# Table sums of the first layer and the ends of all layers rebuilt as pipelines over batches

### What is the reference?

```python
# edge_index = (src, dst), E = 400000; x (12500, 64)
def L0(edge_index, edge_type, x, rel, att_w, att_b, W, b):
    att = sigmoid(concat(x[src], rel[edge_type]) @ att_w + att_b)
    return tanh(segment_sum(att * x[dst], src) @ W.T + b)
def L1(x, src, dst, W, b):
    agg = segment_sum(x[src], dst); deg = segment_sum(1, dst)
    return where(deg > 0, agg, x) @ W.T + b
def L2(x, edge_index, w):   return segment_sum(x[src] * w, dst)
def L3(x, edge_index, w, w2): return segment_sum(x[src] * (w2 * w), dst)
x = layernorm(x + L0(...)); x = layernorm(x + L1(...))
x = layernorm(x + L2(...)); x = layernorm(x + L3(...))
```

### Which lines change?

The table sums become a pipeline: GpSimd adds the three tables (two additions for each batch), DVE adds `acc` and weights both halves in one instruction, and buffers for the later steps are doubled; bias b0 enters as a row of ones in `zT`, and the layer norm of a batch is run in the same loop, two to four steps behind. At l = 0 a node's own row and the missing bias are added to `acc` ahead of the one product with W1, whose bias is a 65th row; the degrees go through HBM (`deg_d`) to be laid out by tiles. At l = 1 and 2 the turning back is a PE transpose where it was a product with the identity. In all layers the centring takes the mean's scale in the same instruction, and square root, reciprocal, scaling and store are done for each of four slices as soon as its batches are finished. `acc` is zeroed in pieces.

```diff
-SLICES = [(0, 32), (32, 64), (64, 84), (84, T)]
+SLICES = [(0, 28), (28, 56), (56, 84), (84, T)]
+ACC_CLEARS = [(0, 8), (8, 12), (12, NB)]
...
-        zb = arena[:, 4702:4702 + BT_ * F]
-        hb = arena[:, 5150:5150 + BT_ * F]
+        zb = [arena[:, at:at + BT_ * F] for at in (4702, 7390)]
+        hb = [arena[:, at:at + BT_ * F] for at in (5150, 7838)]
+        zT = [arena[0:F + 1, at:at + BN] for at in (3806, 6494)]
...
+                if b == 11:
+                    store(0, 0)
...
+                    if l == 1:
+                        sp.dma_start(deg_d, acc[F:F + 1, 0:NP]).then_inc(row_w, 16)
+                        sp.wait_ge(row_w, 48)
+                        sp.dma_start(degs, deg_d.rearrange("o (t p) -> (o t) p", p=P)).then_inc(row_l, 16)
...
+            def clear_acc(lo, hi):
+                pool.memset(acc[0:F + 1, lo * BN:hi * BN], 0.0).then_inc(acc_zero, 1)
+            for b in range(NB):
+                first, second, third = (stage[b % 2][:, k * BN:(k + 1) * BN] for k in range(NTAB))
+                pool.wait_ge(tb_in[b % 2], (b // 2 + 1) * (16 * NTAB))
+                pool.tensor_tensor(first, first, second, ALU.add).then_inc(tab_sum, 1)
+                pool.wait_ge(tab_sum, 2 * b + 1)
+                pool.tensor_tensor(first, first, third, ALU.add).then_inc(tab_sum, 1)
+                if b == 0:
+                    pool.memset(mem[:, DENSE_AT:AR], 0.0).then_inc(dense_zero, 1)
+                if b == 1:
+                    pool.memset(mem[:, STAGED:LISTS_AT], 0.0).then_inc(dense_zero, 1)
+                if b >= 2:
+                    pool.wait_ge(sum_done, b - 1)
+                    clear_acc(b - 2, b - 1)
             pool.wait_ge(sum_done, NB)
-            pool.memset(mem[:, DENSE_AT:AR], 0.0).then_inc(dense_zero, 1)
-            pool.memset(mem[:, AR + T * F:LISTS_AT], 0.0).then_inc(dense_zero, 1)
+            clear_acc(NB - 2, NB)
+            pool.memset(mem[:, AR + T * F:STAGED], 0.0).then_inc(dense_zero, 1)
             for l in range(3):
-                if l == 0:
-                    pool.wait_ge(var_done, NB)
-                else:
-                    pool.wait_ge(o_done[l - 1], NB)
-                pool.memset(acc[0:F + 1, 0:NP], 0.0).then_inc(acc_zero, 1)
+                if l:
+                    for lo, hi in ACC_CLEARS:
+                        pool.wait_ge(o_done[l - 1], hi)
+                        clear_acc(lo, hi)
...
+            def turned_sums(b):
                 act.wait_ge(zt_ps[0], b + 1)
-                act.copy(zT[0], ps_T).then_inc(zt_sb[0], 1)
-                act.wait_ge(hb_done, b + 1)
-                act.activation(hb, hb, ACT.Tanh).then_inc(th_done, 1)
+                if b >= 2:
+                    act.wait_ge(b_done, b - 1)
+                act.copy(zT[b % 2][0:F, :], ps_T[b % 2][0:F, :]).then_inc(zt_sb, 1)
+            def tanh(b):
+                act.wait_ge(b_done, b + 1)
+                if b >= 2:
+                    act.wait_ge(y_done, b - 1)
+                act.activation(hb[b % 2], ps_B[b % 2], ACT.Tanh).then_inc(th_done, 1)
...
-            def root(k):
-                act.wait_ge(var_done, (k + 1) * NB)
-                act.activation(stat[:, T:2 * T], stat[:, T:2 * T], ACT.Sqrt, bias=epsc[:, 0:1],
-                               scale=1.0 / F).then_inc(sd_done, 1)
-            for b in range(NB):
-                square(0, b)
-            root(0)
+            def roots(k, b):
+                for lo, hi in SLICES:
+                    if b == hi // BT_ - 1:
+                        act.wait_ge(var_done, k * NB + b + 1)
+                        act.activation(stat[:, T + lo:T + hi], stat[:, T + lo:T + hi], ACT.Sqrt, bias=epsc[:, 0:1],
+                                       scale=1.0 / F).then_inc(sd_done, 1)
+            for step in range(NB + 4):
+                if step < NB:
+                    turned_sums(step)
+                if 0 <= step - 1 < NB:
+                    tanh(step - 1)
+                if 0 <= step - 2 < NB:
+                    square(0, step - 2)
+                roots(0, step - 4)
...
+            def turn_sums(b):
+                pe.wait_ge(z_done[0], b + 1)
+                if b >= 2:
+                    pe.wait_ge(zt_sb, b - 1)
                 for k in range(BT_):
-                    last = pe.transpose(ps_T[:, k * P:(k + 1) * P], zb[:, k * F:(k + 1) * F], ident[:, :])
-                last.then_inc(zt_ps[l], 1)
-                pe.wait_ge(zt_sb[l], b + 1)
+                    last = pe.transpose(ps_T[b % 2][0:F, k * P:(k + 1) * P], zb[b % 2][:, k * F:(k + 1) * F], ident[:, :])
+                last.then_inc(zt_ps[0], 1)
+            def times_w0(b):
+                pe.wait_ge(zt_sb, b + 1)
+                if b >= 2:
+                    pe.wait_ge(th_done, b - 1)
                 for k in range(BT_):
-                    last = pe.matmul(to[:, k * F:(k + 1) * F], zT[l][:, k * P:(k + 1) * P], wT,
+                    last = pe.matmul(ps_B[b % 2][:, k * F:(k + 1) * F], zT[b % 2][:, k * P:(k + 1) * P], w0T[:, :],
                                      start=True, stop=True)
-                last.then_inc(b_done[l], 1)
-            for b in range(NB):
-                zpath(0, b, w0T[:, :], ps_B[0])
+                last.then_inc(b_done, 1)
+            for b in range(NB + 1):
+                if b < NB:
+                    turn_sums(b)
+                if b:
+                    times_w0(b - 1)
...
-                def sums_out(b, l=l, M=M, rhs=rhs):
+                def sums_out(b, l=l):
+                    if b >= 2:
+                        pe.wait_ge(o_used[l], b - 1)
+                    for k in range(BT_):
+                        at = acc[0:F, (b * BT_ + k) * P:(b * BT_ + k + 1) * P]
+                        last = pe.transpose(ps_O[b % 2][:, k * F:(k + 1) * F], at, ident[0:F, 0:F])
+                    last.then_inc(o_done[l], 1)
+                def turn_own(b):
+                    pe.wait_ge(z_done[1], b + 1)
+                    if b >= 2:
+                        pe.wait_ge(own_add, b - 1)
+                    for k in range(BT_):
+                        last = pe.transpose(ps_T[b % 2][:, k * P:(k + 1) * P], own[b % 2][:, k * XW:(k + 1) * XW], ident[:, :])
+                    last.then_inc(zt_ps[1], 1)
+                def times_w1(b, l=l):
+                    pe.wait_ge(own_add, b + 1)
                     if b >= 2:
                         pe.wait_ge(o_used[l], b - 1)
                     for k in range(BT_):
                         t = b * BT_ + k
-                        last = pe.matmul(ps_O[b % 2][:, k * M:(k + 1) * M], acc[0:M, t * P:(t + 1) * P], rhs,
+                        last = pe.matmul(ps_O[b % 2][:, k * F:(k + 1) * F], acc[0:F + 1, t * P:(t + 1) * P], w1T[:, :],
                                          start=True, stop=True)
                     last.then_inc(o_done[l], 1)
-                for b in range(NB + 1):
-                    if b < NB:
+                if l == 0:
+                    pe.wait_ge(row_l, 48)
+                    pe.transpose(ps_dg, degs, ident[0:T, 0:T]).then_inc(deg_ps, 1)
+                    for b in range(NB + 1):
+                        if b < NB:
+                            turn_own(b)
+                        if b:
+                            times_w1(b - 1)
+                else:
+                    for b in range(NB):
                         sums_out(b)
-                    if l == 0 and b:
-                        c = b - 1
-                        pe.wait_ge(z_done[1], c + 1)
-                        if c:
-                            pe.wait_ge(zt_sb[1], c)
-                        for k in range(BT_):
-                            last = pe.transpose(ps_T[:, k * P:(k + 1) * P], own[c % 2][:, k * F:(k + 1) * F],
-                                                ident[:, :])
-                        last.then_inc(zt_ps[1], 1)
-                        pe.wait_ge(zt_sb[1], c + 1)
-                        if c >= 2:
-                            pe.wait_ge(yl_done, c - 1)
-                        for k in range(BT_):
-                            last = pe.matmul(ps_B[c % 2][:, k * F:(k + 1) * F], zT[1][:, k * P:(k + 1) * P],
-                                             w1T[0:F, 0:F], start=True, stop=True)
-                        last.then_inc(b_done[1], 1)
...
+            def table_sum(b):
+                v.wait_ge(tab_sum, 2 * (b + 1))
+                if b:
+                    v.wait_ge(z_done[0], b)
+                v.tensor_tensor(tsum, stage[b % 2][:, 0:BN], acc[:, b * BN:(b + 1) * BN], ALU.add).then_inc(sum_done, 1)
                 v.wait_ge(sum_done, b + 1)
-                link(v.tensor_tensor(tsum, tsum, acc[:, b * BN:(b + 1) * BN], ALU.add))
-                tv = tsum.rearrange("p (j f) -> p j f", f=2 * F)
-                for t in range(2):
-                    v.tensor_tensor(tv[:, :, t * F:(t + 1) * F], tv[:, :, t * F:(t + 1) * F],
```

(170 more changed lines are left out.)

27 lines of the change are left out of this document (11 added, 16 removed).

### What did one profiled run look like?

How to read it: one execution, slowest core, us unless ns; L and a number is a source line. 1 busy time by engine, 2 the same in 40 slices (tenths; PEclk the granted TensorE clock), 3 DMA queues, 4 the chain that set the end, 5 groups by cost and what they waited for, 6 DMA issues and landing times. The chain is left out here.

```text
span 11341.4 us, 169992 instructions
## 1 busy us (share of the span) xinstructions
PE 8140.4 (72%) x50598; PEld 5841.4 (52%) x50599; DVE 7676.4 (68%) x18686; ACT 5286.9 (47%) x11630; POOL 8397.3 (74%) x7474
## 2 busy tenths in 40 slices
PE   3777777767777744555656679888888698888887
PEld 2545555555555532444545555555545555555445
DVE  6776666666665538866666559877776598777765
ACT  2644444434333314443333338765544387655442
POOL 4888888888888845777777737777777577777775
PEclk6756666666666656777787869999999799999997
DMA  5343333333333331111111111111111111111111
GB/s 146 37 48 39 38 37 38 38 38 39 38 39 38 39 71 45 29 29 29 29 29 28 27 28 30 30 29 29 29 28 27 35 30 29 30 29 29 28 27 32
DMA packets 690515, 416.79 MB, mean 37 GB/s; under 512 B 488171, under 2 KB 599947, under 8 KB 688344
## 3 DMA queue, kind: packets, MB, share of 16 engines
q0 software_dynamic: 479520, 263.96, 17.9%
q1 hardware_dynamic: 209208, 141.70, 4.7%
q10 hardware_dynamic: 880, 0.23, 0.0%
HBM read 294.68 MB, written 110.67 MB: 36 GB/s over the span
## 5 line engine op out<-in xcount | busy, mean ns | idle before, releaser
L744 POOL DMA_INDIRECT mem<-xt,mem x5325 | 5042.0, 947 | 1680.6 <-issue 1619.7
L681 POOL DMA_INDIRECT table<-mem,idx x2125 | 3305.8, 1556 | 741.9 <-issue 636.6
L1048 PE MATMUL ps<-mem 128*128 128x392 f32 (+5 forms) x6750 | 2707.5, 518 | 224.0 <-DVE mem L1561 106.5
L1561 DVE TENSOR_SCALAR mem<-ps,mem 128x392 f32<-128x392 f32 (+5 forms) x4050 | 2459.2, 627 | 0.0
L1575 DVE TENSOR_TENSOR mem<-mem,ps 128x392 f32 (+2 forms) x3150 | 1805.4, 573 | 851.3 <-PE ps L1048 631.3
L867 ACT ACTIVATE mem<-iota_f,mem 128x128 f32<-128x128 f32 x4050 | 1272.4, 390 | 2242.8 <-PE ps L1048 2231.8
L1081 PE MATMUL ps<-mem 128*64 128x64 f32 (+1 forms) x10650 | 954.8, 243 | 1468.0 <-DMA mem<-xt,mem 1467.3
L1060 PEld LDWEIGHTS ps<-mem,xs 128*64 128x64 f32 (+1 forms) x16464 | 1606.1, 152 | 495.9 <-issue 461.2
L1081 PEld LDWEIGHTS ps<-mem 128*64 128x64 f32 (+1 forms) x10650 | 800.0, 153 | 1958.9 <-DMA mem<-xt,mem 1864.4
L1060 PE MATMUL ps<-mem,xs 128*64 128x94 f32 (+1 forms) x16464 | 1758.6, 265 | 4.5 <-DVE acc L1581 4.5
L1048 PEld LDWEIGHTS ps<-mem 128*128 128x128 f32 (+1 forms) x6750 | 1094.9, 180 | 890.3 <-issue 428.8
(11 more groups left out here) (172 smaller groups left out, 7509.4 us busy)
## 6 DMA issues: line engine op xcount, KB each, us to landing
mem<-xt,mem POOLq DMA_INDIRECT x5325, 2.4
mem<-key_rows SPq DMA_DIRECT2D x425, 160.0 KB, 3.3
table<-mem,idx POOLq DMA_INDIRECT x2125, 3.1
table<-mem POOLq DMA_DIRECT2D x3, 6304.0 KB, 41.0
mem<-table SPq DMA_DIRECT2D x42, 448.0 KB, 5.2
mem<-in_x_dram SPq DMA_DIRECT2D x403, 16.0 KB, 2.0
xt<-xs SPq DMA_DIRECT2D x6, 1024.0 KB
mem<-in_x_dram SPq DMA_DIRECT2D x300, 1.2 KB
```

Source lines behind the costliest of these rows:

```text
L681: pool.indirect_dma_start(out=tables[i % NTAB][:, :], out_offset=bass.IndirectOffsetOnAxis(ap=idx[:, i % (IDXS * GC):i % (IDXS * GC) + 1], ...
L744: pool.indirect_dma_start(out=gbuf[:, o:o + F], out_offset=None, in_=xt[l][:, :], in_offset=bass.IndirectOffsetOnAxis(ap=src_q[q % 2].bitc ...
L1048: last = pe.matmul(ps_d[b % PSD][:, 0:w], lo_l[:, r * P:(r + 1) * P], blk_l[:, r * DT:r * DT + w], start=(k == 0), stop=(k == parts - 1))
L1561: ins = v.tensor_scalar(blk_l[:, r * DT:r * DT + w], iota_p[:, 0:w], kd_q[q % 2][:, at + k:at + k + 1], None, ALU.is_equal)
```

### How long did it take before?

| | us |
|---|---|
| the profiled execution: time / span of the core | 11343.15 / 11341.4 |
| table sums (DVE, L1432), first and last start | 4126.7, 4309.4 |
| first gather of x of the whole kernel (L744) | 4371.7 |
| product with W1 (PE, L1095), first and last start | 6592.0, 6704.7 |
| stores of x at l = 0 begin, four issues take 12.46 | 6723.8 |
| stores of x at l = 1 begin, four issues take 12.38 | 9027.4 |
| last gather of the kernel (L744) starts | 11268.5 |
| zeroing `acc` (POOL, L733), each of 3 | 10.547 |

### Faster or slower?

New time over old: 0.9819, so faster.

The kernel after takes 11140.91 us (median of 4 runs, 11135.82 to 11142.30) against 11345.52 us (4 runs): ratio 0.9819, 95% interval 0.9805 to 0.9834. The profiled execution took 11140.31 us, with a span 202.8 us shorter than before.

A forecast was written before the change was run, and what follows sets the result against it. Four stretches that nothing overlaps, where gathers or the kernel's end wait for stores of x, were taken as the bound. Savings of 113 + 50 + 26 = 189 us, kept as 180, gave 11,165 us, 80% range 11,120 to 11,220.

The forecast's parts named there:

- What bounds the kernel where the change acts: Table sums and ends of l = 0, 1, 2: nothing overlaps them, gathers or kernel end wait for stores of x.
- Table stage: First sum to first gather: 245 to about 132 us, 113 saved; fourteen batches 112 us, plus 20 us.
- 8 us forecast: Table stage: estimated length of one batch after the change, against 14.05 us before; 112 us for fourteen.
- GpSimd's two additions: Table stage: 4 to 6 us a batch, from DVE's 1.09 us for the same add, doubled for hold-ups by DVE.
- DVE's work: Table stage: DVE's remaining operations and its share of the scalings take about 5.9 us a batch, by sizes in the rows.
- End of l = 0: 146 us now, through two products and a serial hand-over; one product remains, 95 us after, 50 saved.
- The forecast batch of 5 us: End of l = 0: DVE and PE have about 5 us of work a batch each, 70 us for fourteen.
- a serial hand-over gone: End of l = 0: the 146 us run through two products and a serial hand-over; part of the 50 us saved.
- Ends of l = 1 and l = 2: Four scalings (6.90 us) and most of the stores' 12.42 us move under the batches: about 13 us saved each, 26 in all.
- 2.7 us was the forecast's own figure: Ends of l = 1 and l = 2: a batch takes 3 us now, bound by PE, and 2.7 us after.
- The strongest way to a slower kernel: First stretch: GpSimd's additions and DVE block each other, a batch over 27 us, kernel about 11,380 us; chance of slower 0.02.
- for the seams: Whole kernel: of the summed 189 us saved, 180 kept, the difference allowed for seams between stretches.

### Why was the prediction right, and where its terms were off?

The main cause of the measured 204.6 us (11345.52 to 11140.91, ratio 0.9819) is that in the table stage the batches no longer run one behind the other. With only that taken away from the new kernel, the stage grows by 66.0 us, from 157.4 to 223.4 (it was 255.0), the largest part that a run ties to one cause. The next is one product less with W1 at the end of l = 0: with that product done twice, the stretch grows by 34.1 us, from 87.8 to 121.9 (it was 153.9). The gains of one stage are not additive, so both are to be read as sizes.

- **What bounds the kernel where the change acts** (the gathers wait for the stores of x, so a stretch saved is time saved): right. The four stretches save 210.3 us in the trace, the gather phases stay within 3 us of their length, and the span falls by 202.8 us.
- **Table stage, forecast 113 us, measured 97.6.** The mechanism was right, and the mis-sized term is the batch: 8 us forecast, 8.96 measured, which in fourteen is 13 of the 15 us. GpSimd's two additions, forecast at 4 to 6 us, take 2.30 + 2.49 = 4.8 us. DVE's work was forecast at 5.9 us by rows taken with GpSimd idle; with the additions left out a batch takes 6.27 us. Beside them, DVE's operations with two inputs in SBUF have to wait: the product with the attention goes from 1.09 to 1.98 us in the mean. Without the additions the stage is 39.8 us shorter, and 27.1 of these are the three DVE operations that sum and weight a batch. For that reason moving the three-table sum off DVE, the most visible part of the rewrite, was worth next to nothing: with the sum back on DVE (3.23 us a batch) the stage takes 158.8 us instead of 157.4. DVE also waits 12.1 us for four square roots, of which the forecast had no term.
- **The rest of the table stage's gain.** Without the overlap the stage is still 32 us shorter than before. Its batches take about as long as before (184.7 us from the first batch's start on DVE to the last one's, against 182.7), but they hold the norm as well: from the last batch's start to the first gather there are 24.3 us instead of 62.2, less 4.4 us by which DVE starts later, behind GpSimd's additions. The norm runs in time in which DVE was waiting.
- **End of l = 0, forecast 50 us, measured 66.1.** The forecast batch of 5 us was 4.25 (6506.7 to 6561.9 us in 13 batches), 10.5 of the 16 us. The forecast gave two reasons, one product instead of two and a serial hand-over gone. The first is right: 34.1 of the 66.1 us. The second is right only in part, as the kernel before was not serial here. A batch took 8.91 us, and PE was busy for 7.9 of them (the spans of the rows overlap a little):

```profile
6639.54 3.25 PE L1095 MATMUL ps<-w1T,acc 65*128 65x65 f32 x14
...
6642.58 1.70 PE L1107 MATMUL ps<-ident,mem 128*64 128x128 f32 x7
...
6645.27 3.25 PE L1114 MATMUL ps<-w1T,mem 64*128 64x64 f32 x14 [0.99 <-ACT mem L895]
...
6648.44 2.82 PE L1095 MATMUL ps<-w1T,acc 65*128 65x65 f32 x12
```

The wait of 0.99 us is the hand-over, some 13 us in all. With the product done twice in the new form PE never pauses and a batch takes 7.36 us. Of the 32.0 us by which that kernel's stretch is still shorter than before, 22.4 lie in the batches and 10.7 behind the last one; 1.1 us go to a later start. No run splits these further. With all overlap taken away the stretch takes 159.4 us, 5.5 more than before: the overlap has to be there, but most of it was there before.

- **Ends of l = 1 and l = 2, forecast 13 us each, measured 28.0 and 18.6.** This is the step that failed. The forecast took the gain from scalings and stores that move under the batches, and so from the part behind the last batch alone. Split at DVE's first and last sum with x, the end of l = 2 is (us, rounded):

| | last gather to the first sum | thirteen batches | last sum to the end |
|---|---|---|---|
| before | 8.4 | 38.8 | 25.7 |
| after, with root, reciprocal and scalings behind the last batch | 6.3 | 30.3 | 23.3 |
| after | 6.3 | 34.9 | 13.0 |

The 13 us are about what the part behind the last batch lost, 12.7 us. Left out were 3.9 us in the batches, which go from 2.99 to 2.69 us although they take the scalings in (2.7 us was the forecast's own figure), and 2.1 us ahead of the first sum. The moving is not the larger part either: it takes 10.2 us from behind the last batch and puts 4.6 us into the batches, since DVE is the engine without slack and does the scalings there. That is 5.6 us, and the same 5.6 us at l = 1. The other 13.0 of the 18.6 us lie elsewhere: a batch without scalings goes from 2.99 to 2.33 us, 8.5 us in thirteen; 2.1 us come ahead of the first sum, as seven transposes take 1.0 us where seven products took 3.0; and 2.4 us come behind the last, as the centring of a batch is no longer one step behind its sum. Before, DVE waited 10.9 us for PE at these sums, and after, 2.0. A scaling instruction of its own for the mean costs 3.1 us in an end. The transposes were not tried alone.

- **The difference between those two ends**, 9.4 us, is no effect of the pipeline at all. At the end of l = 1 before, a scaling of 7 columns waited 9.29 us for GpSimd's memset of `acc` to finish, which is 9.1 us over its 0.17. At the end of l = 2 no memset runs. The fused centring took that instruction away; with it back, its meetings with the shorter memsets last up to 4.45 us at the end of l = 0 and 1.65 us at the end of l = 1. The forecast had no term for it.
- **The strongest way to a slower kernel**, GpSimd and DVE blocking each other until a batch takes 27 us, named a real effect and put it far too high: 2.7 us a batch (8.96 against 6.27 with the additions left out). Its time was also summed wrongly: 14 batches of 27 us and 20 us more are 398 us against 245, and less the 76 us of the other stretches that gives about 11,420 us, not 11,380.

The sum came out near, 11,165 against 11,140.91 us, and that is luck in part: an overestimate of 15 us in the table stage stands against underestimates of 16, 15 and 6 us and 9 us "for the seams" that the stretches did not lose, while the phase ahead of the tables, which the forecast left out, ended 7 us later. The cause of that last one, and of the gather phases that were 4 to 5 us longer in the kernel with the doubled product, is open.

### What carries over to other kernels?

Where a stage of several engines is a chain for each batch, price the overlap first, by the busiest engine's work in a batch against the length of a batch now: in the table stage DVE waited 6.03 of 14.05 us for one product, at the end of l = 0 PE was already busy for 7.9 of 8.91 us, and half of what was gained there came from less work for PE. Offloading from that engine comes second and may be worth nothing if the helper reads the same memory. Moving work under a loop gains only what the loop's bounding engine does not have to do: when DVE bounds the loop, a moved DVE operation comes back in it (10.2 us taken from behind the loop cost 4.6 us inside). And look for single instructions far over the median of their group (min/median/max of a line): one of 9.29 us in a group of 0.17 us was a tenth of a stage, and no wait in the profile named it.

### What did the runs show of the hardware?

- Of a DVE operation with two inputs in SBUF and a GpSimd addition, the one that starts second waits for the first. A DVE add of 128x896 takes 1.08 us; one that started 0.58 us into an addition took 2.45 us and ended 0.95 us after it. A multiply of that size that started 0.02 us ahead of an addition kept its 1.09 us, and the addition took 3.01 us instead of 2.07. Reductions beside additions kept 0.61 to 0.62 us. The Trainium skill, page "SBUF — State Buffer", section "Who interferes with whom", states that a DVE instruction with two SBUF inputs contends with a GpSimd instruction that reads SBUF, and not with one that only writes it; this trace agrees in both: during a GpSimd memset the two-input centring kept its length.

```profile
8826.62 6.07 POOL L748 MEMSET acc<- 65x7168 f32 x1 [18.46 <-PE ps L1151]
...
8830.85 0.62 DVE L1524 SCALAR_TENSOR_TENSOR mem<-stat,mem 128x448 f32<-128x448 f32 x1
```

- A `tensor_scalar` of 7 columns that met such a memset lasted until 0.02 to 0.03 us after its end: 9.29 us in the kernel before, 4.45 and 1.46 us in the kernel with the mean scaled by an instruction of its own, against 0.17. So did a copy of 7 columns at the end of l = 0 after the change, 3.58 us against 0.17:

```profile
6542.38 6.07 POOL L748 MEMSET acc<- 65x7168 f32 x1 [45.82 <-PE ps L1168]
...
6544.89 3.58 DVE L1719 COPY mem<-att 128x7 f32<-128x7 f32 x1
```

The same section of the Trainium skill's page "SBUF — State Buffer" says that copies and `tensor_scalar` can take the port pair that the two engines share, and that the one that comes second then waits for the whole instruction of the first; the three kernels' rows agree with it.

- A square root between two tanh costs ScalarE two table loads. Each of the five in the stage took 1.28 us, and DVE's wait for one slice's root was up to 4.97 us: there the load started at 4245.73 us, behind that step's copy, tanh and square on ScalarE, and the root ended at 4247.34 us. The Trainium skill's page "ScalarE: Activation LUTs", section "What ACT_TABLE_LOAD costs", gives 1283 ns for the load itself, and the trace agrees.
- Seven transposes of 64x128 tiles took 1.0 us at a granted clock of 0.50 (1.2 GHz), and the seven products with the identity that they replaced, 3.0 us at the same clock.
